# Two attention blocks on eight cores: context pieces loaded ahead of block two's value weight, and two weight splits moved

## The chip, the cores and the metric

The kernel runs as one launch on all 8 cores of one Trainium2 chip, without any communication between the cores. The time is that of the slowest core, in microseconds on the device. Before the change it is 356.7 us, the median of 3 runs (356.19, 356.7 and 383.28).

Each core has five engines that run their own instruction streams in order and meet through semaphores: TensorE (PE in the profile, with PEld for its weight loads), VectorE (DVE), ScalarE (ACT), GpSimd (POOL) and SyncE (SP), which here only issues DMA transfers.

## The reference

```python
x = x + L0_xattn(layernorm(x), ctx)     # (x@WqT+bq) (ctx@WkT+bk)T * scale, softmax, @ (ctx@WvT+bv); (x + attended) @ WoT + bo
x = x + L0_ffn(layernorm(x))            # x + a gated mixture of rank-16 updates, gates from row 0 of the batch
x = x + L1_xattn(layernorm(x), ctx, ctx, mask)   # 16 heads of 32, masked, softmax, out @ Wo + bo
x = x + L1_ffn(layernorm(x))            # x U1 V1 + b1, gelu, U2 V2 + b2
```

`x` is (2, 1024, 512), `ctx` is (2, 2048, 512), all in fp32. Each core owns one batch and a quarter of its tokens (256 rows, plus two copies of row 0 for the gates, 258 in all), and has the whole context of that batch.

## The kernel before, in words

**Precision.** Most fp32 products are made as three matmuls of halves: each operand is split into a high part (a rounded copy, written by ScalarE) and a low part (operand minus high part, written by VectorE or GpSimd). A "split" of a 512x512 piece is four copies of 128x512 on ScalarE and four subtractions. Three products of halves (`THREE`) replace one product.

**Block one** (`first_stage`) runs after one order written out by hand, `block_one_order()`. Each engine walks through the same list `ORDER` and does its own part of each step, so the list fixes the order on every engine and also on SP's queue. What an engine waits for is counted from the same list (`increments`, `ACT_AT`, `DVE_AT`, `POOL_AT`). The steps that matter here:

- `k(n, i)`: a tile of the second attention's keys for 512 context rows, 12 matmuls (line 162 by `accumulate`), read out by ScalarE and VectorE into `k_part` and stored to DRAM (`scratch_k`, SP, line 373). `v(n, i)`: a tile of its values, 12 matmuls at line 884, which need the split of `wv1` (`split` with `VALUE_PIECE`, halves in `w_kv`).
- `score`, `peak`, `exp`, `total`: the first attention's scores against the whole context, their exponentials in `probsT`, and on GpSimd the 15 additions that make their sum (line 476).
- `part(n)` splits a quarter of the exponentials, `split_ctx(n)` a quarter of the context (`ctx_high` at line 515, `ctx_low` at line 727), and `attend(n)` multiplies both, 48 matmuls at line 918. `part` and `split_ctx` with n of 2 or more wait until attend n - 2 is over, as they write into the same buffers. `sums` multiplies the total with ones (line 908) and takes its reciprocal (line 742).
- `attended(c)`: attended rows into `oT`, split by ScalarE (line 532) and GpSimd (line 455, `oT_low`). `value(o)`: they are multiplied with the first attention's value weight, whose split is `split_w(0)` (`w_v`), and VectorE makes `rT` of it (line 758). `out0(t)`: `rT` times the output weight, whose split is `split_w(1)` (`w_o`). Both products are at line 846.

**Staging.** Nine megabyte-sized pieces and one more go through four stage slots: `PIECES` numbers them, piece i lies in slot i mod 4, and is loaded by SP when piece i - 4 has been split (or, for a piece of the context, attended). In the kernel before the order is wk1, ctxT 0 to 3, wv1, ctx 0 to 3: context piece 3 shares slot 1 with wv1, and its load waits for wv1's split. The split of wv1 itself writes over `w_kv`, and waits until the last key tile has been computed. The low halves of a context piece are written in place, over the stage slot. `wo0T` is loaded into slot 3 after attend 1, and split in place. The high half of `w_v` shares its place with two of the four `k_part` buffers, so `split_w(0)` waits for their last stores. The high half of `w_o` shares its place with `ctx_high` 0, so `split_w(1)` waits for attend 2.

**After attend 3** SP loads the first four heads' keys back from DRAM (`load_head`) into places that include stage slots 0 and 1, and then, after `value(3)`, block two's query weight. Block two (`second_stage`, `third_stage`) follows on all engines without a barrier.

Of the kernel before, what the change touches and what calls it, by code (L numbers as in the profile page):

```python
# [24 lines left out]
CT = C // P  # L25
KT = SK // P
NCH = SK // 512
# [23 lines left out]

PIECES = ["wk1"] + [("ctxT", n) for n in range(NCH)] + ["wv1"] + [("ctx", n) for n in range(NCH)]
VALUE_PIECE = PIECES.index("wv1")
SLOTS = 4
EARLY = HPQ * QT * 2
# [5 lines left out]
def block_one_order():  # L63
    def k(n, *tiles):
        return [("k", n, i) for i in tiles]

    def v(n, *tiles):
        return [("v", n, i) for i in tiles]

    def each(kind, count, *of):  # L70
        return [(kind, *of, i) for i in range(count)]

    def summed(kind, g, count):

        return [step for t in range(count) for step in ((kind, t), ("moments", g, t))] + each("norm", count, g)

    def early(begin, end):
        return [("early", i) for i in range(begin, end)]

    def score(n):  # L80
        return [("score", n * CT + i) for i in range(CT)]

    return (
        each("moments", QT + 1, 0) + each("norm", QT + 1, 0) + [("rows_turn", 0, c) for c in range(CT)] + [("spread",), ("split_w", 3)] + each("query", CT)
        + [("split", 0), ("folded", 0), ("folded", 1), ("split", 1), ("folded", 2), ("folded", 3), ("query_bias",)]
        + k(0, 0, 1) + [("split", 2), ("small",)] + k(0, 2, 3) + score(0)
        + [("split", 3)] + k(1, 0, 1, 2, 3) + score(1) + [("split", 4)] + k(2, 0, 1) + score(2) + [("split_ctx", 1)] + score(3)
        + [("split_ctx", 0)] + k(2, 2) + [("peak_turn",)] + k(2, 3) + [("peak",), ("exp",), ("total",), ("part", 0)]
        + k(3, 0, 1) + [("part", 1)] + k(3, 2, 3) + [("attend", 0), ("split", VALUE_PIECE), ("part", 2), ("split_ctx", 2), ("attend", 1)]
        + [("part", 3), ("split_ctx", 3), ("split_w", 0), ("split_w", 1), ("attend", 2), ("sums",), ("attend", 3)]  # L90
        + each("attended", CT) + v(0, 0) + each("value", CT) + v(0, 1)
        + summed("out0", 1, QT + 1) + v(0, 2, 3) + [("split_w", 2)] + v(1, 0)
        + [("rows_turn", 1, c) for c in range(CT)] + [("logit",), ("down",), ("gate",)] + v(1, 1)
        + [("gate_turn",)] + v(1, 2) + summed("up", 2, QT) + v(1, 3) + v(2, 0)
        + [("rows_turn", 2, c) for c in range(CT)] + each("query1", CT) + v(2, 1)
        + [step for i, (n, tile) in enumerate(EARLY_BESIDE)
           for step in v(n, tile) + early(EARLY_PARTS * i, EARLY_PARTS * (i + 1))]
        + early(EARLY_PARTS * len(EARLY_BESIDE), EARLY) + v(3, 3)
    )
# [37 lines left out]
ACT_AT, DVE_AT, POOL_AT = counts_after()  # L137
# [143 lines left out]
def first_stage(nc, d, s, sh, m, sem):  # L281
# [3 lines left out]
    ctxT, stage, w_kv, w_q_v, w_k = m.ctxT, m.stage, m.w_kv, m.w_q_v, m.w_k  # L285
# [16 lines left out]
    act_done, dve_done, pool_done, const_ready = sh.act_done, sh.dve_done, sh.pool_done, sh.const_ready  # L302
# [13 lines left out]
    def split_of(i):  # L316

        raw = stage[i % SLOTS]
        if PIECES[i][0] == "ctxT":
            return [half[PIECES[i][1]] for half in ctxT], raw  # L320
# [17 lines left out]
    def sync(sp):  # L338
        def wide(w):
            return w.rearrange("(t p) n -> p t n", p=P)  # L340

        def load_piece(i):
            slot, what = i % SLOTS, PIECES[i]
            if i >= SLOTS:
                before = PIECES[i - SLOTS]
                if before[0] == "ctx":
                    sp.wait_ge(attend_done, before[1] + 1)
                else:
                    sp.wait_ge(dve_done, DVE_AT[("split", i - SLOTS)])
                    sp.wait_ge(pool_done, POOL_AT[("split", i - SLOTS)])  # L350
            if what[0] == "ctxT":
                src = wide(d["ctxT"])[:, :, what[1] * 512:(what[1] + 1) * 512]
            elif what[0] == "ctx":
                src = wide(d["ctx"])[:, what[1] * CT:(what[1] + 1) * CT, :]
            else:
                src = wide(d[what])
            sp.dma_start(stage[slot][:, :, :], src).then_inc(stage_loaded[slot], 16)

        for t, at, rows in TILES:
            sp.dma_start(xs[0:rows, t, :], d["x"][at:at + rows, :]).then_inc(x_loaded[t], 16)  # L360
        sp.dma_start(w_q_v[:, :, :], wide(d["wq0T"])).then_inc(wq0_loaded, 16)
        sp.dma_start(w_k[:, :, :], wide(d["wk0"])).then_inc(wk0_loaded, 16)
        for i in range(SLOTS):
            load_piece(i)
        sp.dma_start(bo1[:, :], d["bo1"].partition_broadcast(P)).then_inc(bias_loaded, 16)
        for step in ORDER:
            kind = step[0]
            if kind == "k":
                i = K_ORDER.index(step)
                sp.wait_ge(act_done, ACT_AT[step])  # L370
                sp.wait_ge(dve_done, DVE_AT[step])
                for half in range(2):
                    sp.dma_start(s["k"][half, step[2], :, step[1] * 512:(step[1] + 1) * 512],
                                 k_part[half][i % K_SLOTS][:, :].bitcast(F32)).then_inc(k_stored[i % K_SLOTS], 16)
            elif kind == "split" and step[1] + SLOTS < len(PIECES):
                load_piece(step[1] + SLOTS)
            elif kind == "attend" and PIECES.index(("ctx", step[1])) + SLOTS < len(PIECES):
                load_piece(PIECES.index(("ctx", step[1])) + SLOTS)
            elif kind == "small":
                for half, src in enumerate((mask_hi[:, :].bitcast(F32), mask_lo[:, :])):  # L380
                    sp.wait_ge(dve_done, DVE_AT[step])
                    sp.dma_start(s["mask"][half].rearrange("(p n) -> p n", p=P), src).then_inc(mask_stored, 16)
            elif kind == "peak":
                sp.wait_ge(ring_done, RING_AT[("folded", CT - 1)] + 1)
                sp.dma_start(w_q_v[:, :, :], wide(d["wv0T"])).then_inc(wv0_loaded, 16)
                for dst, src in ((down_w, "downT"), (router, "routerT")):
                    sp.dma_start(dst[:, :, :], wide(d[src])).then_inc(lora_loaded, 16)
                sp.dma_start(up_w[:, :], d["up"]).then_inc(lora_loaded, 16)
            elif step == ("value", CT - 1):
                sp.wait_ge(ring_done, RING_AT[step] + 1)  # L390
                sp.dma_start(w_q_v[:, :, :], wide(d["wq1"])).then_inc(wq1_loaded, 16)
            elif step == ("attend", 1):
                sp.wait_ge(attend_done, 2)
                sp.dma_start(raw_w[1][:, :, :], wide(d["wo0T"])).then_inc(wo0_loaded, 16)
            elif step == ("attend", NCH - 1):
                sp.wait_ge(attend_done, NCH)
                sp.wait_ge(mask_stored, 32)
                for i in range(K_SLOTS):
                    sp.wait_ge(k_stored[i], 32 * len(K_ORDER) // K_SLOTS)
                for head in range(HPQ):  # L400
                    sh.load_head(sp, head)
            elif step in (("v", 1, CT - 1), ("v", NCH - 1, CT - 1)):
                sp.wait_ge(ring_done, RING_AT[step] + 1)
                for head in ((6, 7) if step[1] == 1 else (8, 9)):
                    sh.load_head(sp, head)
            elif step == ("out0", QT):
                sp.wait_ge(ring_done, RING_AT[step] + 1)
                for quad in range(QUADS):
                    sh.load_q_rows(sp, quad)
                sh.load_head(sp, HPQ + 1)  # L410
            elif step == ("query1", QUADS - 1):
                for quad in range(QUADS):
                    sp.wait_ge(act_done, ACT_AT[("query1", quad)])
                    sp.wait_ge(dve_done, DVE_AT[("query1", quad)])
                    for head in range(HPQ):
                        sh.load_q(sp, quad, head, [half[head * HD:(head + 1) * HD, quad, :] for half in q_part])
                    if quad == 0:
                        sp.wait_ge(ring_done, RING_AT[step] + 1)
                        sh.load_head(sp, HPQ)
# [1170 lines left out]
```

## Time and profile before

| | |
|---|---|
| median of 3 runs | 356.7 us |
| the profiled execution | 353.95 us |
| its span on the slowest core (3) | 352.2 us |
| spans of the eight cores | 347.5 to 352.2 us |
| TensorE busy | 329.9 us (94%) |
| VectorE, ScalarE, GpSimd busy | 224.1, 150.2, 114.6 us |

The span goes from a core's first instruction to its last. The profile is of one execution; a core's timeline is in microseconds from the start of its span. TensorE's matmuls are pipelined: one that is listed with 0.28 us can follow its neighbour after 0.12 us.

### The profile page before, as it was taken

To read this page: it belongs to the slowest core of one execution; us is meant where nothing else is said; L and a number is where in the kernel's file an instruction comes from. 1 tells how busy PE (TensorE), PEld (TensorE's weight loads), DVE (VectorE), ACT (ScalarE), POOL (GpSimd) and SP (SyncE) were. 2 spreads that over 40 slices of the span, in tenths; PEclk is the share of its full clock that TensorE was granted. 3 is DMA by queue.
4 is the path that set the end of the run, shared out by engine and by line. 5 is a ranking of instruction groups with operands and counts; after the bars stand their busy time and mean duration, and the time that the engine had idled before them with its cause. 6 is when DMAs were issued, how large, how long until landed. Compare 5 with 4: busy or idle time off the path is not lost.

```text
span 352.2 us, 6343 instructions; the slowest of 8 cores (347.5 to 352.2 us)
## 1 busy us (share of the span) xinstructions
PE 329.9 (94%) x2401; PEld 260.6 (74%) x2401; DVE 224.1 (64%) x383; ACT 150.2 (43%) x235; POOL 114.6 (33%) x94
## 2 busy tenths in 40 slices
PE   1499999999999599999999999999999999999896
PEld 1389898898899599677698876666666666665695
DVE  4365672769687472444657889887977885685511
ACT  0264523233754532041222125546546556883363
POOL 4403110100492024182400005566666766400400
PEclk9999999999999899999999999999999999999999
DMA  7999999680999619950264215207903980000001
GB/s 93 264 340 268 219 202 226 202 222 20 102 254 202 204 20 218 243 115 0 54 153 122 63 51 147 61 2 153 207 2 73 269 289 2 2 2 3 1 6 55
DMA packets 23166, 45.18 MB, mean 128 GB/s; under 512 B 4570, under 2 KB 7642, under 8 KB 21452
## 3 DMA queue, kind: packets, MB, share of 16 engines
q1 hardware_dynamic: 21984, 44.49, 51.4%
q10 hardware_dynamic: 1152, 0.28, 1.5%
q8 instruction: 20, 0.33, 0.4%
q14 instruction: 10, 0.08, 0.1%
HBM read 34.03 MB, written 8.93 MB: 122 GB/s over the span
## 4 chain that ended last, share of the span: by engine, by line
PE 80%; DMA 10%; DVE 5%; POOL 1%; ACT 1%; issue 1%; SPq 0%; DVEq 0%; ACTq 0%
PE ps L162 17%; PE ps L884 13%; PE ps L846 10%; PE ps L1069 9%; PE ps L1275 8%; PE ps L1263 8%; DMA w_q_v<-in_wq0T 4%; PE ps L1282 3%; DMA scratch_k<-k_part 3%; DMA stage<-in_ctx 3%; DVE part_max L1203 3%; PE ps L1477 2%; PE ps L1471 2%; PE ps L918 2%; PE ps L1441 2%; DVE inverse L1178 1%
## 5 line engine op out<-in xcount | busy, mean ns | idle before, releaser
L1124 ACT ACTIVATE exps<-ps 128x1024 f32<-128x1024 f32 x64 | 62.9, 1024 | 40.6 <-PE ps L1263 40.6
L1100 POOL TENSOR_TENSOR pair_sum<-exps,exps 128x1024 f32<-128x1024 f32 x24 | 57.2, 2385 | 66.8 <-ACT exps L1124 66.8
L1203 DVE TENSOR_REDUCE part_max<-ps 128x1 f32<-128x512 f32 x96 | 61.3, 680 | 13.7 <-PE ps L1069 13.4
L1069 PE MATMUL ps<-k_aug,q_aug 100*128 100x512 f32 x128 | 48.1, 429 | 0.8 <-DVE part_max L1203 0.7
L884 PE MATMUL ps<-w_kv,ctxT 128*128 128x512 f32 x192 | 48.5, 396 | 0.0
L162 PE MATMUL ps<-ctxT,w_kv 128*128 128x512 f32 x192 | 45.1, 392 | 0.0
L884 PEld LDWEIGHTS ps<-w_kv,ctxT 128*128 128x128 f32 x192 | 35.8, 188 | 8.5 <-issue 0.5
L1263 PEld LDWEIGHTS ps<-q_aug,k_aug 100*128 100x128 f32 x256 | 36.9, 188 | 6.9 <-issue 2.1
L162 PEld LDWEIGHTS ps<-ctxT,w_kv 128*128 128x128 f32 x192 | 35.6, 188 | 7.4
L1263 PE MATMUL ps<-q_aug,k_aug 100*128 100x256 f32 x256 | 40.5, 286 | 0.0
L1275 PE MATMUL ps<-exps,v_sb 128*32 128x256 f32 x512 | 34.4, 385 | 0.0
L1069 PEld LDWEIGHTS ps<-k_aug,q_aug 100*128 100x128 f32 x128 | 23.0, 188 | 14.8 <-DVE part_max L1203 10.9
L557 ACT ACTIVATE v_sb<-ps 128x512 f32<-128x512 f32 x16 | 9.6, 598 | 49.0 <-PE ps L884 48.9
L554 ACT ACTIVATE k_part<-ps,bk 128x512 fp32r<-128x512 f32 x16 | 10.9, 687 | 33.2 <-PE ps L162 28.1
L706 DVE SCALAR_TENSOR_TENSOR k_part<-ps,bk,k_part 128x512 fp32r<-128x512 f32 x16 | 11.8, 740 | 18.8 <-ACT k_part L554 17.6
L162 PEld LDWEIGHTS ps<-folded,ctxT 128*128 128x128 f32 x192 | 23.4, 189 | 0.2
L162 PE MATMUL ps<-folded,ctxT 128*128 128x258 f32 x192 | 23.5, 282 | 0.0
L754 DVE TENSOR_REDUCE early_max<-ps 128x1 f32<-128x1024 f32 x16 | 19.5, 1224 | 5.2 <-PE ps L1069 5.2
L1275 PEld LDWEIGHTS ps<-exps,v_sb 128*32 128x32 f32 x512 | 13.5, 109 | 12.4 <-issue 5.4
L918 PE MATMUL ps<-exps_high,ctx_high 128*128 128x258 f32 x64 | 18.9, 296 | 3.8 <-DVE ctx_low L727 3.8
L918 PE MATMUL ps<-exps_low,ctx_high 128*128 128x258 f32 x64 | 18.7, 292 | 0.0
L918 PE MATMUL ps<-exps_high,ctx_low 128*128 128x258 f32 x64 | 18.6, 291 | 0.0
(193 smaller groups left out, 499.5 us busy)
## 6 DMA issues: line engine op xcount, KB each, us to landing
k_aug<-scratch_k SPq DMA_DIRECT2D x48, 256.0 KB
scratch_k<-k_part SPq DMA_DIRECT2D x32, 256.0 KB, 8.4
stage<-in_ctxT SPq DMA_DIRECT2D x4, 1024.0 KB, 18.1
stage<-in_ctx SPq DMA_DIRECT2D x4, 1024.0 KB, 9.7
q_aug<-q_part SPq DMA_DIRECT2D x48, 32.0 KB, 1.9
w_q_v<-in_wq0T SPq DMA_DIRECT2D x1, 1024.0 KB, 12.9
w_k<-in_wk SPq DMA_DIRECT2D x1, 1024.0 KB, 16.0
stage<-in_wk SPq DMA_DIRECT2D x1, 1024.0 KB, 19.5
```

The source lines that it names most:

```text
L162: last = nc.tensor.matmul(out, w, x, start=(k == 0), stop=(k == len(pairs) - 1))
L706: v.scalar_tensor_tensor(out=k_part[1][slot % K_SLOTS][:, :], in0=ps[:, bank(step), :], scalar=bk1[:, step[2]:step[2] + 1], in1=k_part[0][ ...
L754: v.tensor_reduce(m.early_max[:, i // 2, i % 2:i % 2 + 1], ps[:, at:at + 2, :].rearrange("p n k -> p (n k)"), AX_X, ALU.max).then_inc(dve_ ...
L846: last = mm(out, w, x, start=(k == 0), stop=(k == len(pairs) - 1))
L884: last = mm(out, w, x, start=(j == 0), stop=(j == len(pairs) - 1))
L918: last = mm(ps[:, c, 0:NT], rows[a][:, k, cols(c)], exps[b][:, k, :], start=(n + k + i == 0), stop=(n == NCH - 1 and k == CT - 1 and i == ...
L1069: return nc.tensor.matmul(out, q_aug[u][:, h, cols(t)], k_aug[(u * HPQ + h) % HEAD_SLOTS][:, n * 512:(n + 1) * 512], start=True, stop=True)
L1100: nc.gpsimd.tensor_tensor(pair_sum[j % 2][:, :, :], probs[2 * j % P_SLOTS][:, :, :], probs[(2 * j + 1) % P_SLOTS][:, :, :], ALU.add).then_ ...
L1124: nc.scalar.activation(probs[g % P_SLOTS][:, :, :].rearrange("p (a b) q -> p a (b q)", a=2), ps[:, at:at + 2, :], ACT.Exp).then_inc(exp_do ...
L1203: v.tensor_reduce(part_max[:, h * QT + t, n:n + 1], ps[:, bank, :], AX_X, ALU.max).then_inc(first_read, 1)
L1263: last = mm(ps[:, SECOND[g % 2] + h // 2, h % 2 * OWN:(h % 2 + 1) * OWN], k_aug[(u * HPQ + h) % HEAD_SLOTS][:, cols(kt)], q_aug[u][:, h, : ...
L1275: last = mm(ps[h * HD:(h + 1) * HD, BOTH, 0:OWN], v_sb[kt // CT][:, kt % CT, (u * HPQ + h) * HD:(u * HPQ + h + 1) * HD], probs[g % P_SLOTS ...
```

## The change

It does three things. The context pieces are loaded ahead of wv1, in the order 0, 2, 1, 3, so that piece 1 stays in slot 3, piece 3 gets slot 0 (free after the last ctxT split), and wv1 gets slot 1 behind context piece 0: it is loaded after attend 0. The split of wv1 moves from ahead of attend 1 to behind `sums`, so that the splits of the last two context pieces come ahead of it. The split of the value weight, `split_w(0)`, moves to a place ahead of attend 1, and that of the output weight, `split_w(1)`, behind `attended`. SP's head loads wait in addition for the split of wv1, as its raw half lies where a head goes.

```diff
-PIECES = ["wk1"] + [("ctxT", n) for n in range(NCH)] + ["wv1"] + [("ctx", n) for n in range(NCH)]
+PIECES = ["wk1"] + [("ctxT", n) for n in range(NCH)] + [("ctx", n) for n in (0, 2, 1, 3)] + ["wv1"]
...
-        + k(3, 0, 1) + [("part", 1)] + k(3, 2, 3) + [("attend", 0), ("split", VALUE_PIECE), ("part", 2), ("split_ctx", 2), ("attend", 1)]
-        + [("part", 3), ("split_ctx", 3), ("split_w", 0), ("split_w", 1), ("attend", 2), ("sums",), ("attend", 3)]
-        + each("attended", CT) + v(0, 0) + each("value", CT) + v(0, 1)
+        + k(3, 0, 1) + [("part", 1)] + k(3, 2, 3) + [("attend", 0), ("part", 2), ("split_ctx", 2), ("split_w", 0), ("attend", 1)]
+        + [("part", 3), ("split_ctx", 3), ("attend", 2), ("sums",), ("split", VALUE_PIECE), ("attend", 3)]
+        + each("attended", CT) + [("split_w", 1)] + v(0, 0) + each("value", CT) + v(0, 1)
...
                 for i in range(K_SLOTS):
                     sp.wait_ge(k_stored[i], 32 * len(K_ORDER) // K_SLOTS)
+                sp.wait_ge(dve_done, DVE_AT[("split", VALUE_PIECE)])
+                sp.wait_ge(pool_done, POOL_AT[("split", VALUE_PIECE)])
                 for head in range(HPQ):
                     sh.load_head(sp, head)
```

## Rows read from the trace of the kernel before

**Rows 1.** The page's first part: busy time, share of the span, instructions.
```profile
PE 329.9 (94%) x2401; PEld 260.6 (74%) x2401; DVE 224.1 (64%) x383; ACT 150.2 (43%) x235; POOL 114.6 (33%) x94
```
**Rows 2.** Waits of TensorE, core 3: us in total, times, longest.
```profile
PE ps L918 <- DVE ctx_low L727: 3.8, 1, 3.8
...
PE ps L1069 <- DVE part_max L1203: 0.7, 2, 0.4
```
**Rows 3.** The chain that ended last, core 3, 100 to 160: start, us, what.
```profile
102.48 0.65 POOL o_all L476
...
105.07 1.07 POOL o_all L476
...
107.94 10.42 DMA stage<-in_ctx
...
121.69 7.39 PE ps L918 x48
```
**Rows 4.** Timeline of TensorE, core 3: start, us, instruction, count.
```profile
117.31 0.60 PE L908 MATMUL ps<-o_all,ones 128*128 128x258 f32 x2
...
128.92 1.31 PE L884 MATMUL ps<-w_kv,ctxT 128*128 128x512 f32 x5
...
132.63 0.74 PE L846 MATMUL ps<-oT_low,w_v_high 128*128 128x258 f32 x4
```
**Rows 5.** Busy time by stretch, core 3: length, each engine, granted clock, DMA share.
```profile
118.00:130.00 12.00, 8.31 (x53) 8.17 (x54) 9.87 (x16) 6.77 (x14) 0.00 (x0) 0.86 0.17 65
```
**Rows 6.** Timeline of TensorE, core 2.
```profile
119.62 0.36 PE L918 MATMUL ps<-exps_high,ctx_high 128*128 128x258 f32 x1 [1.81 <-DVE ctx_low L727]
...
125.45 2.91 PE L884 MATMUL ps<-w_kv,ctxT 128*128 128x512 f32 x12
...
129.93 0.39 PE L846 MATMUL ps<-oT_low,w_v_high 128*128 128x258 f32 x1 [0.25 <-POOL oT_low L455]
```
**Rows 7.** Spans and mean granted clock of three of the cores.
```profile
core 2: 349.1 us, clock 1.000
core 3: 352.2 us, clock 0.995
core 4: 352.0 us, clock 0.993
```
**Rows 8.** Waits of TensorE, core 4.
```profile
PE ps L918 <- DVE ctx_low L727: 4.2, 1, 4.2
```
**Rows 9.** Timeline of ScalarE, core 3: in brackets the idle time before.
```profile
105.98 1.07 ACT L538 ACTIVATE exps_high<-probsT 128x1032 fp32r<-128x1032 f32 x1 [1.44 <-PE ps L918]
106.96 2.18 ACT L515 ACTIVATE ctx_high<-stage 128x512 fp32r<-128x512 f32 x4
...
129.58 1.42 ACT L532 ACTIVATE oT_high<-oT 128x258 fp32r<-128x258 f32 x4 [4.84 <-DVE oT L749]
```
**Rows 10.** Timeline of VectorE, core 3.
```profile
103.24 3.45 DVE L685 TENSOR_TENSOR w_kv<-stage,w_kv 128x512 fp32r<-128x512 f32 x3
...
108.86 2.49 DVE L727 TENSOR_TENSOR ctx_low<-stage,ctx_high 128x512 fp32r<-128x512 f32 x4
112.81 1.24 DVE L739 TENSOR_TENSOR exps_low<-probsT,exps_high 128x1032 fp32r<-128x1032 f32 x1 [1.46 <-ACT exps_high L538]
...
126.28 1.76 DVE L742 RECIPROCAL o_all<-ps 128x258 f32<-128x258 f32 x1
```
**Rows 11.** The store of keys issued at 101.4, core 3, and its landing.
```profile
L373 SPq DMA_DIRECT2D scratch_k<-k_part x1: 612/612/612, 101.4 to 101.4; - x1
...
DMA to landing us min/median/max: 9.0/9.0/9.0
```
**Rows 12.** Timeline of GpSimd, core 3.
```profile
106.10 1.75 POOL L467 TENSOR_TENSOR w_kv<-stage,w_kv 128x512 fp32r<-128x512 f32 x1
130.08 2.85 POOL L455 TENSOR_TENSOR oT_low<-oT,oT_high 128x258 fp32r<-128x258 f32 x4 [22.23 <-ACT oT_high L532]
```
**Rows 13.** The page's sixth part: DMA issues, size, us to landing.
```profile
stage<-in_wk SPq DMA_DIRECT2D x1, 1024.0 KB, 19.5
```

## The prediction

> **What bounds the kernel now.** I began with the page's table of busy shares [rows 1]: TensorE is busy for 329.9 us, 94% of the span. Little can be won but from its idle time, so the second view is what TensorE waited for on the slowest core, core 3 [rows 2]. The start of the kernel aside, which the change doesn't touch, it holds one wait of size: 3.8 us, once, for `ctx_low`, the low half of a context piece. Third, the chain of waits [rows 3] says where those 3.8 us come from. To read from top to bottom: GpSimd is still adding up `total` (line 476), only then does its quarter of the split of wv1 (1.75 us [rows 12]), that releases the queue's load of context piece 3 at 107.94, the load takes 10.42 us, ScalarE and VectorE split the piece, and attend 3 starts at 121.69. It then takes 7.39 us to the end of its 48 matmuls. The timeline of TensorE [rows 4] gives the idle edge: the two `sums` matmuls end at 117.91.
>
> The second price of the gap is the clock. In 118 to 130 the granted clock is 0.86 on average [rows 5], that is, TensorE at the lower of its two levels (1.2 GHz) for part of attend 3, after it had stood still for 3.8 us. Core 2 shows the same 48 matmuls without it: after only 1.81 us of standing still they run from 119.62 to 125.45, 5.83 us [rows 6], against 128.92 - 121.69 = 7.23 on core 3 [rows 3, 4]. So the stall costs core 3 3.78 + 1.40 = 5.2 us.
>
> It does not cost every core that. The span is that of the slowest core, so I need the others [rows 6 to 8]: core 3 352.2 us, core 4 352.0 (a wait of 4.2 and, as attend 3 there shows the same stretch of low clock, about 1.5 more: 5.7), core 2 349.1 (a wait of 1.8 and nothing else). The remaining five begin at or below core 4's span and end below these three by the same sum.
>
> **The change, part by part** (core 3; T is the start of v(0,0), 128.92 before.)
>
> *Loads.* Context pieces go where their slots are free early; ctx3 goes into slot 0 right after the last ctxT split, tens of us before it is needed. What is late next is wv1: it takes ctx0's slot, so the queue may ask for it when attend 0 ends, at 105.98 by ScalarE's next instruction, which waits for the same [rows 9], against 107.94 for ctx3 before. Number and size of the transfers stay, and both stand behind the same stores of keys, so wv1 lands no later than ctx3 did: 118.36 = 107.94 + 10.42 [rows 3]. I take 118.4.
>
> *ScalarE and VectorE up to attend 3.* The wv1 split leaves its place (VectorE 3.45 us beside GpSimd [rows 10]); split_w(0) comes in ahead of attend 1, and this brings a new wait ahead of other work: it needs k(3,0) and k(3,1) stored. Behind it on ScalarE are part 3 and split_ctx 3, and attend 3 waits for them. ScalarE: part 2 at 105.98, split_ctx 2 from 106.96 for 2.18 [rows 9], so it is at split_w(0) by 109.1; the last of those stores, issued at 101.4, took 9.0 us [rows 11] and landed at 110.4. Hence split_w(0) 110.4 to 112.6 (four as ctx_high, 2.18), part 3 to 113.7 (1.07). VectorE: part 3 to 114.9 (1.24), split_ctx 3 to 117.4 (2.49 for four) [rows 10]. TensorE is through with `sums` at 117.9. So the wait is gone with 0.4 us to spare, attend 3 starts at 117.9, runs 5.83 and T' is 123.7: 5.2 us earlier than 128.92.
>
> *v(0,0) behind wv1.* ScalarE splits it from 118.4 to 120.6, VectorE first has the reciprocal of `sums` (1.76 [rows 10], 117.9 to 119.7) and then three quarters of 0.62, to 121.6; GpSimd's quarter took 1.75 [rows 12] and ends at 122.4. T' is 123.7: 1.3 us to spare. The cover is attend 3; if it is gone, each us of lateness is one us.
>
> *split_w(1) behind attended.* Here is a real cost. Before, oT_low on GpSimd started at 130.08 = T + 1.16 and took 2.85 for four [rows 12]; the first four low products of value(0) follow without a wait [rows 4], but on core 2, where oT_low came a little later, the fourth of them waits for GpSimd [rows 6]. So its last piece is only just in time. Now four subtractions of w_o on VectorE start at about T' + 2.75 (one ScalarE copy behind oT_high, which starts at 129.58 = T + 0.66 and lasts 1.42 [rows 9]), beside the last two of oT_low. How two such streams slow each other shows in the sum: additions of `total` take 0.65 us until VectorE starts on w_kv at 103.24 and 1.07 beside it [rows 3, 10], and VectorE took 3.45 for three there, 2.49 for four elsewhere. So 2 x 0.3 = 0.6 us on TensorE. From below it could be 0 (if the start slips), from above 1.6, if both are as slow as GpSimd's 1.75 for its larger piece allows: I take 0.6, by the rows of the same 128x258 operation. The Trainium skill, GPSIMD Engine Reference, "Specifications", has GpSimd's SBUF interfaces shared with VectorE where VectorE reads two SBUF inputs, which w_o's subtraction does. By that rule the moved split is badly placed, and the trace agrees with the rule (0.65 against 1.07). The rest hides: rT(0) moves from T + 4.5 to T' + 6.2, but out0 wants rT only after three more value tiles and v(0,1), at T' + 11.4; wo0T is asked for after attend 1 as before (about 111.7), and 10.4 us more is 122.1, against T' + 2.1 = 125.8.
>
> *The queue.* The head loads wait in addition for the wv1 split (122.4), which is over before attend 3 is: nothing. They and all that follows them (wq1, the query rows, later heads) hang on TensorE's steps and move with T. After 130 us the largest of TensorE's waits on core 3 comes to 0.7 in two times, on VectorE [rows 2], none is on a DMA, so nothing with a fixed date stands there to swallow the gain.
>
> **Sum.** Core 3: 352.2 - 5.2 + 0.6 = 347.6. Core 4: 352.0 - 5.7 + 0.6 = 346.9. Core 2: 349.1 - 1.8 + 0.2 (its value(0) already waited for oT_low, so less is added [rows 6]) = 347.5. The slowest is then 347.6: 4.6 us less. The profiled execution itself was 353.95 us, 1.75 around its span, and would be 349.3. It lies 2.75 under the median of the runs, 356.7; against the median I forecast 356.7 - 4.6 = **352.1 us**, 1.3% less. A measurement of this kernel tells about 2% from no change, so this is "within 2%".
>
> **The rivals.**
> *A: the wait is moved, in part.* Either split_w(0) stands on ScalarE for key stores that land later (it decides from 110.8, 0.4 after what I read), or wv1 lands after 119.7. For it: stores and loads share a queue in which each takes 9 to 10 us [rows 3, 11], and the margins are 0.4 and 1.3 us. Against it: on both sides the traffic is the same. Two us of lateness leave a gap too short for the clock to fall: 352.1 + 2 = 354.
> *B: another core sets the end.* Gains go from 1.8 (core 2) to 5.7 (core 4). If in the timed runs the slowest core is one like core 2, the gain is 1.6: 355.1. For it: the wait differs by 2.4 us between cores whose spans differ by 3.
> *C: slower.* wv1 comes late for good. Its place is v(0,0), its price the landing plus 4.0 us (2.18 + 1.75 and handing over) and it decides from a landing at 124.9, 18.9 us after the request. The page has one megabyte with 19.5 us [rows 13]: 125.5 + 4.0 = 129.5, and after 6 us of standing still the 1.4 us of low clock, 130.9 against 128.92: +2.0, so 358.7. Against it: that load stood in the rush of the start, with half a dozen others ahead.
> *D: more than 2%.* The whole idle time from 90 to 130 us is 3.8 us; 7.1 would be needed. It would have to come from somewhere that no row shows, for instance less crowding in the shared memory.
>
> **Chances.** Forecast 0.62, A 0.19, B 0.09, C 0.04, D 0.06. The predicted time is the first case's. The range: from 349.5 (5.7 gained with nothing lost to value(0), plus a median that scatters by 1.5) to 356.0 (B, and a scatter of 1). C and D lie outside. Faster by over 2% 0.07, within 0.90, slower by over 2% 0.03.
>
> **What would show it.** Right: no wait of attend 3 on `ctx_low` on any core; attend 3 in 5.8 us everywhere and the granted clock at 1.00 from 118 to 130; v(0,0) at 123.7 on core 3, wv1's split over by 122.5; an idle place of some 0.6 us in value(0) waiting for `oT_low`; ScalarE waiting about 1.3 us for `scratch_k` at split_w(0); spans of all cores within 2 us of each other. Wrong: a TensorE wait for `w_kv` ahead of v(0,0) (A or C); a wait on `ctx_low` that stays; a wait for `xs` or a head later on that was not there before.

## The result

The changed kernel takes **349.27 us** (median of 4 runs, 348.1 to 351.47). Against the kernel before, run beside it, the ratio is **0.9857**, with a 95% interval of 0.981 to 0.9904. I had forecast 352.1 against 356.7 us, a ratio of 0.987. The ratio fits. The time itself lies 0.2 us below the lower end of my range. My base of 356.7 us was the median of three runs and stood high: the fourth run of before took 353.53 us, and two later sets of 23 runs have medians of 354.77 and 354.5. Ratios in this document compare only executions in which no core stayed at a lower clock from end to end, as some did in the run of before that took 383.28 us. A second comparison with 12 runs of the changed kernel (below) gives 0.9913, from 0.9874 to 0.9953. So the gain is real and small, about 1%; it is not one by 2%.

The profiled execution of the changed kernel took 351.47 us, the slowest of the four. These are its page (the head, the busy shares, the granted clock) and four of the eight core spans:

```profile
span 349.7 us, 6343 instructions; the slowest of 8 cores (344.7 to 349.7 us)
...
PE 331.0 (95%) x2401; PEld 261.3 (75%) x2401; DVE 222.5 (64%) x383; ACT 150.4 (43%) x235; POOL 114.0 (33%) x94
...
PEclk9999999999999899999999999999999999999999
```
```profile
core 0: 344.7 us, clock 1.000
...
core 2: 347.0 us, clock 1.000
...
core 6: 349.6 us, clock 0.994
core 7: 349.7 us, clock 0.994
```

The busy sums answer to [rows 1] and have hardly moved. The spans answer to [rows 7]: core 0 is where I wanted all of them, cores 6 and 7 are 2.0 and 2.1 us above the 347.6 of my sum, and their mean clock of 0.994 says that the stretch at the lower clock is still there. The waits of TensorE on core 7, the slowest (us in total, times, longest), name the reason:

```profile
PE ps L820 <- DVE xn L599: 8.4, 1, 8.4
PE ps L920 <- DVE ctx_low L729: 2.9, 1, 2.9
```

The second row is that of [rows 2], two lines further down in the code. It has shrunk from 3.8 us to 2.9 and not gone. On the eight cores attend 3 stands still for 0, 0, 1.8, 2.1, 1.1, 0, 2.6 and 2.9 us; before it was 3.5, 4.3, 1.8, 3.8, 4.2, 1.0, 2.3 and 1.6. The chain that ended last on core 7 shows what holds it now (start, us, what):

```profile
99.34 12.09 DMA scratch_k<-k_part
...
111.54 0.13 ACT w_v_high L530
...
112.08 1.66 ACT w_v_high L530 x3
113.74 0.97 ACT exps_high L540
...
114.74 1.23 DVE exps_low L741
115.97 2.42 DVE ctx_low L729 x4
118.39 0.14 issue
118.53 7.54 PE ps L920 x48
```

Read from the top: a store of keys, issued at 99.34, takes 12.09 us; ScalarE stands ahead of `split_w(0)` until it has landed; part 3 and split_ctx 3 come behind it, and attend 3 behind them. The load of context piece 3, 10.42 us in [rows 3], is gone from the chain, and a store has taken its place. The timeline of ScalarE has the same in brackets (idle before, and what ended it), to be laid beside [rows 9]:

```profile
103.75 1.07 ACT L540 ACTIVATE exps_high<-probsT 128x1032 fp32r<-128x1032 f32 x1 [5.11 <-PE ps L920]
104.73 2.18 ACT L517 ACTIVATE ctx_high<-stage 128x512 fp32r<-128x512 f32 x4
111.54 2.20 ACT L530 ACTIVATE w_v_high<-w_q_v 128x512 fp32r<-128x512 f32 x4 [4.63 <-DMA scratch_k<-k_part]
...
118.83 2.20 ACT L502 ACTIVATE w_kv<-stage 128x512 fp32r<-128x512 f32 x4 [2.05 <-DMA stage<-in_wv]
```

The last term of my sum, at the far side of attend 3, stands in the timelines of GpSimd, of VectorE and of TensorE:

```profile
127.05 3.30 POOL L457 TENSOR_TENSOR oT_low<-oT,oT_high 128x258 fp32r<-128x258 f32 x4 [4.12 <-ACT oT_high L534]
```
```profile
128.53 3.58 DVE L735 TENSOR_TENSOR w_o_low<-stage,w_o_high 128x512 fp32r<-128x512 f32 x4 [1.01 <-ACT w_o_high L530]
```
```profile
125.90 2.91 PE L886 MATMUL ps<-w_kv,ctxT 128*128 128x512 f32 x12
...
130.41 0.39 PE L848 MATMUL ps<-oT_low,w_v_high 128*128 128x258 f32 x1 [0.28 <-POOL oT_low L457]
```

`oT_low` takes 3.30 us for its four where [rows 12] has 2.85, w_o's subtractions 3.58 where four cost 2.49 alone, and the last low product of the first tile waits. From the start of v(0,0) to that of v(0,1) it is 9.05 us now (125.90 to 134.95) and 8.63 on core 3 before (128.92 to 137.55).

### The profile page after: what moved, and what is told of

The parts are those of the page before. It is cut to its first block, busy times and chain, and to the rows that moved or that the text cites. A ratio compares the mean times of both kernels' runs of the same rounds, so it can differ in the third digit from the quotient of the medians.

```text
span 349.7 us, 6343 instructions; the slowest of 8 cores (344.7 to 349.7 us)
## 1 busy us (share of the span) xinstructions
PE 331.0 (95%) x2401; PEld 261.3 (75%) x2401; DVE 222.5 (64%) x383; ACT 150.4 (43%) x235; POOL 114.0 (33%) x94
## 4 chain that ended last, share of the span: by engine, by line
PE 80%; DVE 7%; DMA 6%; ACT 2%; SPq 1%; issue 1%; POOL 1%; ACTq 0%; DVEq 0%
PE ps L162 18%; PE ps L886 12%; PE ps L848 10%; PE ps L1071 9%; PE ps L1277 9%; PE ps L1265 8%; PE ps L1284 4%; DMA scratch_k<-k_part 3%; DMA w_q_v<-in_wq0T 3%; DVE part_max L1205 3%; PE ps L1479 2%; PE ps L920 2%; PE ps L1473 2%; PE ps L1443 2%; DVE probsT L722 1%; DVE inverse L1180 1%
## 5 line engine op out<-in xcount | busy, mean ns | idle before, releaser
L708 DVE SCALAR_TENSOR_TENSOR k_part<-ps,bk,k_part 128x512 fp32r<-128x512 f32 x16 | 11.8, 740 | 18.1 <-ACT k_part L556 16.8
```

## The experiments

All were compared with the kernel before on the same chip. Medians are over all runs. "Again" is the changed kernel once more. The store that `split_w(0)` waits for last is the second half of k(3,1), the fourth of the last eight that the queue issues (that of [rows 11]). Both halves of a tile count on one semaphore, so "store" below is the time from this issue until both halves have landed, a mean over the eight cores of the one profiled execution of each kernel. "Waits" are the times for which attend 3 stood still in the profiled execution, smallest and largest of the eight cores.

| kernel | median us (runs) | ratio to before, 95% | store us | waits us |
|---|---|---|---|---|
| before | 356.44 (4) | 1 | 8.5 | 1.0 to 4.3 |
| changed | 349.27 (4) | 0.9857, 0.981 to 0.9904 | 11.0 | 0 to 2.9 |
| again | 350.12 (12) | 0.9913, 0.9874 to 0.9953 | 9.2 | 0 to 2.2 |
| w0_behind | 349.66 (7) | 0.9899, 0.9838 to 0.9961 | 11.1 | none |
| w1_behind_v | 350.19 (12) | 0.9894, 0.9853 to 0.9934 | 10.7 | 0 to 2.6 |
| lora_later | 347.44 (6) | 0.9855, 0.9796 to 0.9915 | 7.1 | none |
| lora_w1 | 347.1 (6) | 0.9789, 0.9751 to 0.9827 | 8.0 | 0 to 0.8 |
| before_lora | 351.47 (6) | 0.9899, 0.9858 to 0.994 | 6.0 | 0.7 to 2.8 |
| w1_old | 355.67 (12) | 1.0051, 1.0019 to 1.0084 | 10.8 | 0 to 2.8 |
| before_w1 | 354.76 (12) | 1.0004, 0.9975 to 1.0033 | 9.0 | 0.1 to 5.2 |
| wv1_waits_2 | 347.37 (5) | 0.9811, 0.9775 to 0.9847 | 8.5 | none |

The first four experiments ran on one chip together, the next four on one together. Between them the kernel before has medians of 354.77 and 354.5 us, with 23 runs each; the rest stood beside few runs of before. Ratios that differ by less than half a per cent are therefore told apart by their traces here, not by their times.

**again.** No edit.

> The changed kernel once more, to stand beside the others on the same chip. Theory S (the stores): what is left of the wait ahead of attend 3 is ScalarE standing at split_w(0) for the key stores; on every core the wait of attend 3 is the landing of k(3,1)'s second store plus about 5.8 us (2.2 for split_w(0), 1.1 for part 3, 2.5 for the splits) minus the end of the sums, and where it passes 2 us attend 3 takes 7.3 us in place of 5.8. Ratio to the kernel before 0.985. Rival R (the wait is VectorE's chain, whatever ScalarE does): the wait is the same on all cores and does not follow the landing.

The ratio was 0.9913. The waits of attend 3 again follow the landing: on the cores where ScalarE stood for the store, `split_w(0)` began at 109.65, 111.06 and 110.91, and attend 3 at 116.63, 118.03 and 117.88. That is 6.97 to 6.98 us later each time, and on core 7 of the first trace 6.99. I had written 5.8 here, as I left out part 3's subtraction on VectorE (1.23 us in the chain above); the constancy is what theory S asked for, and rival R, the same wait on all cores, is out. The other half of the expectation did not hold: waits of 2.15 and 2.19 us were each followed by attend 3 in 5.83 us. The clock did not fall.

**w0_behind.**

```diff
-    ... [("attend", 0), ("part", 2), ("split_ctx", 2), ("split_w", 0), ("attend", 1)]
-    + [("part", 3), ("split_ctx", 3), ("attend", 2), ...
+    ... [("attend", 0), ("part", 2), ("split_ctx", 2), ("attend", 1)]
+    + [("part", 3), ("split_ctx", 3), ("split_w", 0), ("attend", 2), ...
```

> split_w(0) moves from ahead of attend 1 to behind split_ctx 3, so nothing stands behind its wait for the key stores but work that is not needed before 118 us. Theory S: no wait on ctx_low on any core, attend 3 in 5.8 us on all, granted clock 1.00 there; against the changed kernel 1 to 3 us less, ratio to before 0.979. Rival R: VectorE's chain is as long as before and the wait of 1 to 3 us stays, or turns up at v(0,0), since split_w(0) now stands ahead of the reciprocal and of wv1's split on VectorE; ratio 0.985 as the changed kernel.

No core waits on `ctx_low` any more, though the store took 11.1 us. So the wait did come through ScalarE's queue, by the one step that was put ahead. But on three of the cores v(0,0) now waits: here core 1, first TensorE's waits, then ScalarE's timeline.

```profile
PE ps L886 <- DVE oT L751: 0.9, 1, 0.9
```
```profile
112.44 2.18 ACT L530 ACTIVATE w_v_high<-w_q_v 128x512 fp32r<-128x512 f32 x4
118.27 2.20 ACT L502 ACTIVATE w_kv<-stage 128x512 fp32r<-128x512 f32 x4 [3.65 <-DMA stage<-in_wv]
```

The expectation put such a wait down to VectorE's longer list. The rows say otherwise: ScalarE stood idle for 3.65 us for wv1 itself, which landed at 118.2, 14.7 us after its request. GpSimd's quarter of the split ends last, at 121.96, and v(0,0) starts at 122.11; the `oT` that the first row names is VectorE's last step but not the late one.

```profile
120.54 1.42 POOL L469 TENSOR_TENSOR w_kv<-stage,w_kv 128x512 fp32r<-128x512 f32 x1 [17.38 <-ACT w_kv L502]
```

Once attend 3 starts on time, it ends before wv1 has been split. The ratio of 0.9899 can't be told from that of "again".

**w1_behind_v.**

```diff
-        + each("attended", CT) + [("split_w", 1)] + v(0, 0) + each("value", CT)
+        + each("attended", CT) + v(0, 0) + [("split_w", 1)] + each("value", CT)
```

> split_w(1) moves from ahead of v(0,0) to behind it, so ScalarE begins it after v(0,0) has been read out and VectorE's subtractions stand beside GpSimd's oT_low no more. Theory S says nothing on it; my term for split_w(1) says: oT_low takes 2.85 us for its four again and not 3.3, value(0) loses its wait for oT_low (0.3 to 0.5 us), and the waits of attend 3 stay: 0.4 us less than the changed kernel, ratio to before 0.984. Rival: the wait in value(0) comes from attended itself and not from split_w(1), and nothing changes.

Core 0's GpSimd timeline:

```profile
125.66 2.85 POOL L457 TENSOR_TENSOR oT_low<-oT,oT_high 128x258 fp32r<-128x258 f32 x4 [4.71 <-ACT oT_high L534]
```

It is 2.85 us again, value(0) waits on no core, and from v(0,0) to v(0,1) it is 8.60 to 8.62 us in place of 9.05 to 9.08. The time can't show 0.4 us (0.9894 against 0.9913, with intervals that overlap); the trace does. The waits of attend 3 stayed, as expected.

**lora_later.**

```diff
                 sp.dma_start(w_q_v[:, :, :], wide(d["wv0T"])).then_inc(wv0_loaded, 16)
-                (the loads of down_w, router and up_w)
...
                 sp.dma_start(raw_w[1][:, :, :], wide(d["wo0T"])).then_inc(wo0_loaded, 16)
+                (the loads of down_w, router and up_w)
```

> The three LoRA loads (0.53 MB) leave their place ahead of the last key stores on the queue and go behind wo0T's load. Theory S: the stores of k(3,0) and k(3,1) land 1.5 to 4 us sooner, ScalarE's wait at split_w(0) falls to 0 or 1 us, and the wait of attend 3 goes on most cores though the order of the splits is untouched; ratio to before 0.980. Rival R: stores land sooner and the wait of attend 3 stays; ratio 0.985. A second rival: the stores are slow on the write side, so they land when they did.

The store takes 7.1 us, no core waits ahead of attend 3 or v(0,0), and the eight spans lie within 1.8 us (343.9 to 345.7). The order of the splits is untouched. On core 3, the slowest, the waits of TensorE and the chain:

```profile
PE ps L820 <- DVE xn L599: 7.3, 1, 7.3
PE ps L848 <- DMA w_q_v<-in_wq0T: 3.1, 1, 3.1
PE ps L1071 <- DVE part_max L1205: 0.7, 2, 0.4
```
```profile
98.68 17.25 PE ps L920 x144
115.92 0.44 PE ps L910 x2
116.36 5.76 PE ps L920 x48
```

Attend 0 to 3 and the sums follow each other with nothing between. All six runs lie between 347.24 and 348.83 us, while those of "again" go from 348.51 to 352.19. That the wait made the runs scatter isn't shown: w0_behind has no wait at attend 3 in its trace, and its runs from 347.84 to 351.1 us scatter as widely.

**lora_w1.** The edits of lora_later and of w1_behind_v together.

> Both mended: LoRA loads behind wo0T's load, and split_w(1) behind v(0,0). If both effects are what they seem, they add: no wait ahead of attend 3, oT_low at 2.85 us for four and no wait for it in value(0), spans within 2 us of each other, 0.4 us less than with the LoRA loads moved alone; ratio to before 0.983. Rival: once the wait ahead of attend 3 is gone, wv1's split is what v(0,0) waits for, and the 0.4 us show nowhere.

0.9789, and so, with the whole interval (0.9751 to 0.9827) below that of "again", a version that beats both kernels; against lora_later the gain is 0.3 us in the medians, which the times can't carry alone. `oT_low` is through 4.0 us after the start of v(0,0) on all cores but core 6, where v(0,0) started late. Two cores still had a store of 11.3 and 11.8 us, and the rival has a case, too: on core 6 v(0,0) waited 0.6 us for wv1's split.

**before_lora.** The edit of lora_later in the kernel before.

> The kernel before the change, with the LoRA loads behind wo0T's load alone. It asks how much of the gain belongs to the new order of pieces and splits. Theory O (the order): context piece 3 is still asked for only when wv1 has been split, at about 107.8, and with the queue emptied sooner it takes 4 to 8 us in place of 8 to 11; ready to multiply 3.2 us after landing, so attend 3 waits 0 to 2 us, and no longer long enough for the clock to fall; ratio to before 0.988. Rival Q (the queue is all): the wait of attend 3 goes entirely, and the ratio is that of the changed kernel with the LoRA loads moved, about 0.983. Rival N: the load takes its 10 us all the same, ratio 1.0.

0.9899. The times can't tell this from what the change itself is worth, and it comes by another road, from the old order. The stores take 6.0 us, yet no core is without a wait. Core 3, SyncE's queue and ScalarE:

```profile
106.05 0.38 SPq L357 DMA_DIRECT2D stage<-in_ctx  x1
```
```profile
115.38 2.19 ACT L515 ACTIVATE ctx_high<-stage 128x512 fp32r<-128x512 f32 x4 [4.57 <-DMA stage<-in_ctx]
```

Piece 3 is asked for at 106.05, behind the split of wv1, and takes 9.3 us. Theory O holds in its main point and in its ratio: with the old order the emptier queue shortens the wait and removes it on no core, while with the new order (lora_later) it goes on all eight. Two of its numbers were too low. The load took 7.4 to 9.5 us on the eight cores, where I expected 4 to 8, and the waits go up to 2.8 us. Nor did the clock always stay up: on cores 1, 4 and 7 it fell, after waits of 2.8, 1.8 and 2.3 us (7.3 us for attend 3), and on core 3 it did not, after 2.7.

**w1_old.**

```diff
-        + [("part", 3), ("split_ctx", 3), ("attend", 2), ("sums",), ...
-        + each("attended", CT) + [("split_w", 1)] + v(0, 0)
+        + [("part", 3), ("split_ctx", 3), ("split_w", 1), ("attend", 2), ("sums",), ...
+        + each("attended", CT) + v(0, 0)
```

> The changed kernel with split_w(1) put back to its old place, behind split_ctx 3 and so ahead of sums and of wv1's split. It needs wo0T, which lands at 117 to 121 us, and attend 2. Expected: ScalarE stands for wo0T, then 2.2 us for it, then 2.2 for wv1 and 1.8 for GpSimd's quarter, so v(0,0) waits until 124 to 127 us where attend 3 ends at 121 to 124; 2 to 3 us slower than the changed kernel, ratio to before 0.995. Rival: attend 3 hides it and the ratio stays at 0.988 to 0.991, in which case that move was not needed.

1.0051: slower than before. Core 1, TensorE's waits and ScalarE's timeline:

```profile
PE ps L886 <- DVE w_kv L687: 4.6, 1, 4.6
```
```profile
120.54 2.20 ACT L530 ACTIVATE w_o_high<-stage 128x512 fp32r<-128x512 f32 x4 [4.88 <-DMA stage<-in_wo0T]
122.64 2.17 ACT L502 ACTIVATE w_kv<-stage 128x512 fp32r<-128x512 f32 x4
```

ScalarE stands for the output weight, wv1 is split only after it, and v(0,0) waits 2.6 to 4.6 us on every core. The place is the expected one, the price about twice what I gave it: 5.5 us over "again" and not 2 to 3. Each such wait comes on top of what is left at attend 3, and the mean clock is below that of "again" on every core (0.988 to 0.995 against 1.000). So the move of `split_w(1)` is a part that the change could not do without.

**before_w1.** In the kernel before, `split_w(1)` alone moved behind `attended`.

> The kernel before, with split_w(1) alone moved behind attended. It prices that move by itself: oT_low at 3.3 us for four in place of 2.85, a wait of value(0) for oT_low of 0.3 us on every core (0.5 us between T and the end of value), everything up to T as before; ratio to before 1.001. Rival: nothing, since VectorE had the reciprocal of the sums late on some cores before and now has it sooner, which gives back 0.4 us there.

1.0004. In the trace it is 9.04 to 9.09 us from v(0,0) to v(0,1), with a wait of 0.27 to 0.28 us for `oT_low` on every core. Against the 8.61 to 8.64 us of cores 0, 1, 3, 4 and 6 of the kernel before, the price is 0.45 us on TensorE. But those are the cores on which attend 3 was slow (7.2 to 7.4 us). On cores 2, 5 and 7 of the kernel before, where it took 5.8, the old order already needed 9.02 to 9.03. VectorE's timeline on core 2 has the reason:

```profile
124.21 1.76 DVE L742 RECIPROCAL o_all<-ps 128x258 f32<-128x258 f32 x1
126.07 1.43 DVE L749 TENSOR_TENSOR oT<-ps,o_all 128x258 f32<-128x258 f32 x4
```

In the old list the reciprocal stands behind both weight splits and ends at 125.97, 0.5 us after attend 3, which ended at 125.45 [rows 6]. With split_w(1) moved, the reciprocal is early, and cores 4 and 5 of this run, with attend 3 in 5.83 us, need 9.04 and 9.05. There the move costs next to nothing: the rival was right for these cores.

**wv1_waits and wv1_waits_2.** One edit, run twice. With the store at 8.5 and 9.0 us in two kernels with the old order and 9.2 to 11.1 in five with the new one, the change itself was suspect: it has wv1 requested at 103 to 106 us, among the stores, where piece 3 was requested at 106 to 108.

```diff
                 if before[0] == "ctx":
                     sp.wait_ge(attend_done, before[1] + 1)
+                    for stored in k_stored[0:2]:
+                        sp.wait_ge(stored, 32 * len(K_ORDER) // K_SLOTS)
```

> The changed kernel with one wait more: the queue asks for wv1 only when k(3,0) and k(3,1) are stored, as the old order did by chance (it asked at 106 to 108 us, the new one at 103 to 105). The fourth of the last eight key stores took 8.5 to 9.0 us on average of the cores in two kernels with the old order and 9.2 to 11.1 in four with the new one. Theory P (the early request of wv1 crowds the stores): the store takes 8.5 to 9 us again, ScalarE's wait at split_w(0) is 1.5 to 2 us shorter and the wait of attend 3 with it, but wv1 lands 1 to 4 us later and may keep v(0,0) waiting; ratio to before 0.985 to 0.992. Rival: the store takes 10 to 11 us still, so it is the rest of the traffic, and the ratio is the changed kernel's or worse.

> The changed kernel with the request of wv1 held back until k(3,0) and k(3,1) are stored, once more, since two of the eight cores ran some 8 us behind the others in the profiled execution and so crowded the memory at another time. Theory P: with all cores abreast the fourth store takes 8.5 to 9 us on average, ScalarE stands at split_w(0) for 0 to 2 us, and attend 3 waits 1 us at most on any core; ratio to before 0.985. Rival (the six cores were quick only because two were late): the store takes 10 to 11 us as in the changed kernel and attend 3 waits 2 us and more on several cores.

The first comparison rests on three runs (0.9893, from 0.9832 to 0.9954), and its trace, by the same rule, is of use on cores 2 to 7 only. There the store took 7.4 us on average, and attend 3 waits nowhere. In the second the store takes 8.5 us, ScalarE stands for it for 0 to 1.6 us, and attend 3 waits nowhere. Core 5, the one with the longest stand of ScalarE:

```profile
108.43 2.19 ACT L532 ACTIVATE w_v_high<-w_q_v 128x512 fp32r<-128x512 f32 x4 [1.60 <-DMA scratch_k<-k_part]
```
```profile
108.42 0.38 SPq L359 DMA_DIRECT2D stage<-in_wv  x1
```

The ratio is 0.9811 (0.9775 to 0.9847). There the request of wv1 comes at 108.42 (at 103.69 on core 7 of the changed kernel), wv1 lands at 116.9, 8.5 us after it, and v(0,0) waits on no core. The early request gained nothing.

That it delayed the stores is supported by more than this one mean, which by itself would be thin: the changed kernel gave 11.0 and 9.2 us in two executions, against 8.5 here. The first of the last eight stores, which lands at about the time of the early request, took 6.1 to 7.3 us in the five kernels with the new order, 6.5 and 6.2 in the two with the old one and 6.2 here. For the last of the eight it is 11.0 to 12.6, 10.0 and 11.0, and 9.8. The gap opens behind the request, as theory P has it. The rival is weakened and not ruled out: cores 0, 1 and 6 issued this store 3 to 4 us later than the quickest core, so here, too, not all cores stored at the same time. The delay came from the kernel's start, and is also why core 6 has a span of 349.2 us without a wait at attend 3: TensorE waited 4.9 to 5.4 us for the first query weight on cores 0, 1, 6 and 7, and 1.3 to 3.2 on the others. In waits_lora_w1 below all cores issue the store within 1.7 us of each other, and it takes 6.2 us, where it took 7.1 and 8.0 in lora_later and lora_w1 without the held request.

**all_three and waits_lora_w1.** Both with the edits of lora_w1; the first with that of w0_behind as well, the second with that of wv1_waits.

> LoRA loads behind wo0T's, split_w(1) behind v(0,0), and split_w(0) behind split_ctx 3. Theory S: the last waits of attend 3 (0.4 and 0.8 us on two cores of the kernel with the first two) go as well, since nothing ahead of it waits for a store; attend 3 in 5.9 us on all cores; ratio to before 0.978. Rival: split_w(0) ahead of wv1's split on VectorE makes attended and v(0,0) wait, as it did for 0.5 to 0.9 us on three cores with the LoRA loads in the old place; ratio 0.980 or more.

> LoRA loads behind wo0T's, split_w(1) behind v(0,0), and the request of wv1 held back until k(3,0) and k(3,1) are stored. With the LoRA loads gone the stores land by 104 to 106 us, so the request is held back by 1 to 2 us only; theory P: the fourth store takes 6 us and not 7 to 8 (11 on two cores), no wait ahead of attend 3 on any core, and wv1 is still split before attend 3 ends; ratio to before 0.978. Rival: nothing is gained over the kernel without that wait, 0.979, or v(0,0) waits for wv1.

For all_three only two runs can be compared (347.84 and 348.64), so there is no ratio; on the six cores of its trace that are of use by that rule (all but 4 and 5) attend 3 takes 5.9 to 6.0 us without a wait, and v(0,0) waits on none. For waits_lora_w1 the ratio is 0.9872 (0.9775 to 0.9969), broad, as it rests on three runs; its profiled execution took 347.13 us, its eight spans lie between 343.5 and 345.4 and the store took 6.2 us. No trace shows anything left to mend at this place in it. Whether it is quicker than lora_w1 or wv1_waits_2 stays open.

## Why the prediction was right or wrong

**What bounds the kernel: right.** The gap ahead of attend 3, its origin in the load of piece 3 behind wv1's split, and the second price in the clock are all borne out: in lora_later, where the gap is gone, attend 3 takes 5.9 us, the clock of each core is 0.999 or 1.000 and the spans are 344 to 346 us; in before_lora, with piece 3 still asked for behind wv1's split, the wait stays on every core. That the slowest core sets the time mattered more than I had made of it: the changed kernel reaches 344.7 us on its best core.

**The new wait on ScalarE: the step that failed.** I took 9.0 us for the key store, from core 3 of the kernel before, and so a stand of 1.3 us at `split_w(0)`, with 0.4 us to spare. On core 7 the store took 12.1 us and the stand was 4.63. The mechanism was seen, the chain behind it too (110.4 to 117.4 is 7.0 us; 6.97 was measured), and the duration was wrong, for a reason that I had written down as an argument for it: "on both sides the traffic is the same". Its amount is, but the change asks for a megabyte 4 us earlier, while the stores are under way, and I never asked what a load issued behind the stores does to them. With the load held back the store took 8.5 us (wv1_waits_2), with it issued among the stores 9.2 to 11.1. The Trainium skill, DMA: Bandwidth & Descriptors, "Queues, rings and completion order", says that data descriptors carry no barrier between them, so that a later one may finish its write before an earlier one. The trace agrees that transfers of one queue overtake each other: on core 0 of the changed kernel the load of `down_w`, issued 0.5 us behind that of the value weight, landed at 96.5 us, ahead of the value weight's 99.4.

**Rival A** was thus what happened on five of eight cores of the profiled execution, by its first branch, and I had given it 0.19. It decides where I said (a start of `split_w(0)` that leaves less than 7.0 us to the end of the sums). The price I gave it, 2 us "too short for the clock to fall", did not hold in general: after 2.1, 2.6 and 2.9 us attend 3 took 7.4. The trace of the kernel before had this already, on a core that I did not read: on core 6 a wait of 2.3 us was followed by 7.34.

**wv1's landing: wrong, without effect.** "No later than ctx3 did" fails: on core 7 it landed at 118.8 where the sums ended at 115.6, 3.2 us behind; ctx3 had landed 0.45 behind. The request came sooner and the load took 15.1 us in place of 10.4. The 1.3 us to spare were only kept by the gap at attend 3, which delayed v(0,0), too; w0_behind, without the gap, pays up to 0.9 us there.

**split_w(1) beside oT_low: right for core 3, sized 0.6, measured 0.45.** The four pieces took 3.30 us, I had 3.45. I had taken the last two of them as slowed by 0.3 each; on core 7 it is the last one alone, with 1.19 us where the others take 0.74. The slowing is mutual, as VectorE's 3.58 against 2.49 shows. before_w1 (on the cores with a slow attend 3) and w1_behind_v give the same 0.45 from both directions. For core 2 I had added 0.2; on such a core the old order lost 0.4 us to the late reciprocal, and the stretch from v(0,0) to v(0,1) grew from 9.03 to 9.08 only.

**The queue after attend 3: right.** Head loads, later weights and the second block moved with T, and no wait stands behind 130 us that was not there before: the largest is again 0.7 us in two times.

**The sum.** Two errors stood against each other. In the profiled execution the span is 2.1 us above my 347.6, by 2.9 us of waiting and 1.5 of low clock less some 2 us by which this execution's earlier stages were ahead (the sums end at 115.6, against 117.9 on core 3 before). In the median the changed kernel does better than that: its fourth run took 348.1 us, with no core's mean clock below 0.999. Its stores were not traced, so why it is quicker stays open. A ratio of 0.9857 against a forecast of 0.987 was thus luck in part: on five of eight cores the wait that I had taken for gone was there, and earlier stages that ran ahead made up for some of it. Kernels whose traces have no wait ahead of attend 3 come out at 0.9899 (w0_behind, which pays at v(0,0)), 0.9855 (lora_later) and 0.9811 (wv1_waits_2), and lora_w1, with 0.8 us left at most and split_w(1) moved besides, at 0.9789. The wait removed in full is therefore worth 1 to 2%, and the times place it no closer.

## What to carry to other kernels

A step put early into an in-order engine's list brings all its waits to the front of the list: before moving it, ask what the new neighbours behind it feed, and take the awaited transfer's longest time over all cores, not the one of the core at hand (here 10.4 us was in the trace of before, on core 4, beside the 9.0 that I took). A transfer that is asked for sooner can land no sooner and slow what is under way; here, holding it back until the transfers that somebody stands for had landed came out at 0.9811, against 0.9857 and 0.9913 for asking early. Read the cores that are not the slowest, too: the price of a low clock after 2.3 us and the late reciprocal both stood in the trace of the kernel before. And transfers that nobody needs for 50 us, as the LoRA weights here (loaded at 90 us, first used at 156 us), belong behind those that somebody does.

## What the runs showed of the hardware

- The same megabyte took 10.4 us when requested at 107.9 (core 3 before), 15.1 when requested at 103.7 among the stores, 8.5 when held back to 108.4 (core 5 of wv1_waits_2). They are different cores and executions.
- TensorE's clock after standing still was no function of the wait's length alone. Attend 3 took 7.3 to 7.4 us after waits of 1.8, 2.1, 2.3, 2.6 and 2.9 us, and 5.8 after waits of 1.8, 2.2, 2.5 and 2.7 on other cores and in other executions. A wait of about 2 us may therefore cost 2 or 3.5.
- Subtractions with two inputs on VectorE and on GpSimd slow each other: where they met, four of 128x512 took 3.58 us in place of 2.49 on VectorE, and four of 128x258 took 3.30 in place of 2.85 on GpSimd. On core 7 of the changed kernel it is single ones that are slowed, VectorE's first two (1.23 us each, where the other two take 0.68) and GpSimd's last (1.19, where the others take 0.74).
